# State-space stage of a four-layer kernel: sixteen copies of the B and C rows, C's row asked for one place sooner, and an inverse deviation by two ACT functions

## Chip, cores and metric

One core of one Trainium2 chip runs the whole kernel. The metric is the device time of one execution in microseconds, the median of three runs. TensorE's clock has two levels, 1.2 and 2.4 GHz; a profile gives the granted clock as a share of the upper one.

## What is computed

Eight sequences of 1024 tokens with 128 channels go through four layers, each followed by a residual addition and a layer normalisation: causal attention, a gated channel mix, a state-space layer, and a three-block quantised network. The change lies in the state-space layer and in the normalisation behind it:

```python
z = sigmoid(x @ Wz + bz);  x_ssm = x @ Wx + bx
Bm = x @ WB + bB;  C = x @ WC + bC            # 16 columns each
dt = softplus(x @ Wdt + bdt)
A_bar = exp(dt[..., None] * -exp(A_log))      # 16 states per channel
x_db = x_ssm[..., None] * (dt[..., None] * Bm[..., None, :])
h_t = A_bar_t * h_(t-1) + x_db_t              # over the 1024 tokens
y_t = sum_n h_t[..., n] * C_t[n]
x = layernorm(x + (y * z) @ Wout + bout)      # (r - mean) / sqrt(var + 1e-5)
```

## The kernel before, in words

The kernel has three blocks, one after the other with a barrier between: `attention_phase` (attention and channel mix), `ssm_phase` (the state-space layer, 319 to 847 us of the profiled execution) and `ffn_phase`. Inside a block each engine has its own list of instructions, and only semaphores order the engines against each other.

`ssm_phase` walks through 128 steps g. Step g belongs to batch b = g // 16 and state n = g % 16, and channels lie on the 128 partitions, the 1024 tokens along the free dimension. For each step:

- ACT makes `decays` = exp(a_n dt) (`decay`, L1253) into one of two PSUM buffers; `decay(g)` waits until scan g - 2 is done.
- POOL makes `xb` = u times row n of B (`scale_b`, L1058), into one of four buffers. It waits for the row in `bn` and for scan g - 4.
- DVE scans the tokens (`scan_state`, L1379) into one of four buffers `h`; scan g waits for the decays, for `xb`, and until the multiplication by C of step g - 4 has read its buffer.
- h is multiplied by row n of C. In the six steps `POOL_STEPS` = 0, 3, 6, 8, 11, 14 POOL does it in one piece (`times_c`, L1065), with the row in one of two buffers `cn`. In the ten other steps DVE does it in two halves (L1386), with the row that PE has spread into a PSUM bank (`spread_c`, L1119).
- PE transposes and sums the products in PSUM (`sum_states`, L1130).

Beside the steps, spread by hand over the sixteen places of a batch, the engines make the next batch's projections (dt, u, z, B, C), and gate, project and normalise the batch before: `gate_y` (L1392), `add_x2` (L1397), `make_u` (L1405), `sum_up` and `aggregate` (L1412, L1418) on DVE; `add_dt` (L1070) and `inverse_std` (L1074 to L1081) on POOL; `normalise` (L1304), `soften` (L1280, L1284) and `gate` (L1293) on ACT.

A row of B or C must stand on all 128 partitions. The projections leave the 32 rows in `rows32`, one row to a partition. `write_rows` (L123) sends the first 22 of them (16 of B, and the six of C that POOL uses) to the DRAM tensor `rows_bc` of shape (2, 22, COPIES, 1024), each row COPIES times, with COPIES = 8; for batch b + 1 this is issued at place n = 12 of batch b. `spread_row` (L1024) reads one row back to 128 partitions: its source has the shape [COPIES, 128 // COPIES, 1024], where the middle dimension repeats the same copy. So a read is 128 packets of 4 KB (512 KB), and a write is 22 x 8 packets (704 KB). SP issues all of these DMAs on one queue, in the order of this loop (L1038 to L1048):

```python
if n == 0 and b: sp.wait_ge(rows_written, 16 * (b + 1))
read_b(g)                                   # waits for scale_b(g - 4)
if n == 12 and b + 1 < BATCH: write_rows(...)
if g >= 5 and (g - 5) % N in POOL_STEPS: read_c(g - 5)   # waits for the C row two before
```

POOL's loop over g does `scale_b(g + 3)`, then `times_c(g - 1)` if g - 1 is a POOL step, then the side work of the place. `inverse_std` on POOL is four instructions on 128 x 8 numbers, the second one a power with exponent -0.5 (L1077), run once for each batch at place n = 6; `inverse_std_x2` (L1085 to L1091) does the same once, in batch 0, for a normalisation left over from the stage before.

Of the kernel before, what the change touches and what calls it, by code (L numbers as in the profile page):

```python
# [8 lines left out]
ALU = mybir.AluOpType  # L9
ACT = mybir.ActivationFunctionType  # L10
# [57 lines left out]

BLOCKS, RANK, LINEARS = 3, 32, 6
K3 = 3 * 2 * N  # L70
COPIES = 8
STEPS = BATCH * N


# [872 lines left out]
def ssm_phase(nc, d, keep):  # L947

    with ExitStack() as ctx:
# [16 lines left out]
        bn, cn, xb = sb("bn", [P, DEEP, T]), sb("cn", [P, 2, T]), sb("xb", [P, DEEP, T])  # L966
        h, hc = sb("h", [P, 4, T]), sb("hc", [P, 4, T])
        stats, mv = sb("s_stats", [P, CH, 6]), sb("s_mv", [P, CH, 2])
        var_eps, rstd, shift = sb("s_var_eps", [P, CH]), sb("s_rstd", [P, CH]), sb("s_shift", [P, CH])
        l_stats, l_mv = sb("l_stats", [P, CH, 6]), sb("l_mv", [P, CH, 2])  # L970
        l_var_eps, l_rstd, l_shift = sb("l_var_eps", [P, CH]), sb("l_rstd", [P, CH]), sb("l_shift", [P, CH])
        decays = ps("decays", 2 * T)

        minus_made = sem("minus_made")
        bn_in = [sem(f"bn_in{k}") for k in range(DEEP)]
        cn_in = [sem(f"cn_in{k}") for k in range(2)]
        a_ready = sem("a_ready")
# [43 lines left out]
        @block.sync  # L1021
        def _(sp):
            def spread_row(row, dst):
                return sp.dma_start(dst, row.unsqueeze(1).broadcast_to([COPIES, P // COPIES, T]))  # L1024

            def read_b(g):
                b, n = divmod(g, N)
                wait(sp, xb_ready, g - DEEP + 1)
                spread_row(d["rows_bc"][b % 2, n], bn[:, g % DEEP, :]).then_inc(bn_in[g % DEEP], 16)

            def read_c(g):
                b, n = divmod(g, N)
                k = pool_count(g)
                wait(sp, hc_pool, k - 1)
                spread_row(d["rows_bc"][b % 2, N + C_ROW[n]], cn[:, k % 2, :]).then_inc(cn_in[k % 2], 16)

            sp.wait_ge(rows_written, 16)
            for g in range(STEPS + 5):  # L1038
                b, n = divmod(g, N)
                if g < STEPS:  # L1040
                    if n == 0 and b:
                        sp.wait_ge(rows_written, 16 * (b + 1))
                    read_b(g)
                    if n == 12 and b + 1 < BATCH:
                        wait(sp, hc_pool, len(POOL_STEPS) * b)
                        write_rows(sp, pr, d["rows_bc"], b + 1)
                if g >= 5 and (g - 5) % N in POOL_STEPS:
                    read_c(g - 5)  # L1048

        @block.gpsimd  # L1050
        def _(pool):
# [17 lines left out]
                pool.wait_ge(relu_done, 2 * b + 2)  # L1069
                pool.tensor_tensor(dt[:, (b + 1) % 2], dt[:, (b + 1) % 2], mag[:], ALU.add).then_inc(dt_ready, 1)  # L1070

            def inverse_std(o):
                pool.wait_ge(mv_ready, CH * o + CH)
                pool.tensor_scalar(var_eps[:], mv[:, :, 1], 1.0, EPS, ALU.mult, ALU.add).then_inc(veps_ready, 1)  # L1074
                pool.wait_ge(veps_ready, o + 1)
                wait(pool, x3_ready, CH * o)
                pool.tensor_tensor(rstd[:], var_eps[:], out.minus_half[:], ALU.pow).then_inc(rstd_ready, 1)  # L1077
                pool.wait_ge(rstd_ready, o + 1)
                pool.tensor_tensor(shift[:], mv[:, :, 0], rstd[:], ALU.mult).then_inc(shift_part, 1)
                pool.wait_ge(shift_part, 2 * o + 1)  # L1080
                pool.tensor_scalar(shift[:], shift[:], -1.0, 0.0, ALU.mult, ALU.add).then_inc(shift_part, 1)  # L1081

            def inverse_std_x2():
                pool.wait_ge(l_mv_ready, CH)
                pool.tensor_scalar(l_var_eps[:], l_mv[:, :, 1], 1.0, EPS, ALU.mult, ALU.add).then_inc(l_veps_ready, 1)  # L1085
                pool.wait_ge(l_veps_ready, 1)
                pool.tensor_tensor(l_rstd[:], l_var_eps[:], out.minus_half[:], ALU.pow).then_inc(l_rstd_ready, 1)
                pool.wait_ge(l_rstd_ready, 1)
                pool.tensor_tensor(l_shift[:], l_mv[:, :, 0], l_rstd[:], ALU.mult).then_inc(l_shift_part, 1)
                pool.wait_ge(l_shift_part, 1)  # L1090
                pool.tensor_scalar(l_shift[:], l_shift[:], -1.0, 0.0, ALU.mult, ALU.add).then_inc(l_shift_part, 1)  # L1091

            pool.memset(out.minus_half[:], -0.5).then_inc(minus_made, 1)
            pool.wait_ge(minus_made, 1)
            for g in range(DEEP - 1):
                scale_b(g)
            for g in range(STEPS + 1):
                b, n = divmod(g, N)
                if g + DEEP - 1 < STEPS:
                    scale_b(g + DEEP - 1)  # L1100
                if g and (g - 1) % N in POOL_STEPS:
                    times_c(g - 1)
                if n == 6 and 2 <= b < BATCH:
                    inverse_std(b - 2)
                if n == 8 and b < BATCH - 1:
                    add_dt(b)
                if n == 10 and b == 0:
                    inverse_std_x2()
                if n == 12 and b == BATCH - 1:
                    inverse_std(b - 1)  # L1110

        @block.tensor
        def _(pe):
# [133 lines left out]
        def _(act):  # L1247
# [48 lines left out]
            def copy_yz(o, f):  # L1296
                act.wait_ge(yzT_half, 2 * o + f + 1)
                wait(act, out_raw, 2 * o)
                act.activation(yzT[:, half(f)], side, ACT.Copy).then_inc(yzT_copied, 1)

            def normalise(o, cs):
                act.wait_ge(shift_part, 2 * o + 2)
                for c in cs:
                    act.activation(x_all[:, o, c, :], res[:, o % 2, c, :], ACT.Identity, scale=rstd[:, c:c + 1],  # L1304
                                   bias=shift[:, c:c + 1]).then_inc(x3_ready, 1)
# [24 lines left out]
            def after_decay(b, n):  # L1330
                if b < BATCH - 1:
                    if n == 0:
                        copy_x2(b, 0)
                    elif n == 1:
                        split_bc(b, 0, 0)
                    elif n == 2:
                        split_bc(b, 0, 2)
                    elif n == 3:
                        split_bc(b, 1, 1)
                    elif n == 4:  # L1340
                        split_dt(b, 0)
                    elif n == 6:
                        soften(b)
                    elif n == 7:
                        soften_more(b)
                    elif n == 12:
                        copy_z(b, 0)
                    elif n == 13:
                        gate(b)
                if n == 5 and b:  # L1350
                    copy_yz(b - 1, 0)
                if 8 <= n < 12 and b >= 2:
                    normalise(b - 2, range(2 * n - 16, 2 * n - 14))
                if b == 0 and n in (11, 14):
                    normalise_x2(range(HC * (n == 14), HC * (n == 14) + HC))
                if b == BATCH - 1 and 13 <= n:
                    normalise(b - 1, THIRDS[n - 13])

            act.preload_act_table_set("natural_log_exp_and_others")
            decay(0)  # L1360
            decay(1)
            for g in range(STEPS):
# [472 lines left out]
```

## Time and profile before

| what | us |
|---|---|
| median of three runs (lowest, highest) | 1023.31 (1009.85, 1026.16) |
| the profiled execution's own time | 1016.64 |
| its span, first to last instruction | 1014.8 |
| attention block, to the first instruction of `ssm_phase` | 319.3 |
| `ssm_phase` | 319.3 to 847.0 |
| first scan of batches 0 to 7 starts at | 329.0, 421.7, 494.5, 552.6, 610.6, 668.6, 726.7, 784.9 |
| `ffn_phase` | 847.0 to 1014.8 |

The profile covers one execution. The busy time of an engine is the time in which at least one of its instructions ran. In the table of stages each engine has its busy microseconds with the number of instructions in brackets, then the granted clock, the mean busy share of the core's 16 DMA engines, and the GB/s that they moved. A wait is put down to the last thing that released it; "issue" is idle time for which the profile shows no releaser.

### The profile page before, as it was taken

What the parts mean: (1) busy time and instruction counts of PE and PEld (TensorE: products, weight loads), DVE (VectorE), ACT (ScalarE), POOL (GpSimd) and SP (SyncE); (2) the same over time, 40 slices, a digit from 0 to 9 for tenths busy, and PEclk for the clock granted to TensorE, in tenths of its full rate; (3) what the DMA queues carried; (4) which work ended last, traced back from release to release, by engine and by line L of the source; (5) the groups of instructions that cost most, each with busy time, mean ns of one, the idle gap of its engine ahead of it and who ended that gap; (6) DMA issues with size and microseconds to landing.
All of it is one profiled execution on the core that took longest, in us unless ns stands there. A gap on an engine that the chain in (4) does not pass through costs nothing. (4 is left out here: it accounts for less than half of the span.)

```text
span 1014.8 us, 14051 instructions
## 1 busy us (share of the span) xinstructions
PE 773.6 (76%) x4492; PEld 582.8 (57%) x4492; DVE 751.0 (74%) x1375; ACT 519.7 (51%) x808; POOL 659.2 (65%) x545
## 2 busy tenths in 40 slices
PE   6899999999953254657777767777776768999985
PEld 5787778778822133435545544655545546778764
DVE  3467767776755474558999898998989996777774
ACT  3444444434343251634566666566576344566666
POOL 0224523443341555588999999999999993666766
PEclk9999999999976576557787988778798669999998
DMA  4000000000011555555555555555555540001102
GB/s 113 22 1 23 21 21 0 21 21 0 0 29 47 125 132 137 128 195 213 206 209 204 213 203 207 210 205 213 205 213 203 206 177 1 1 22 32 32 21 63
DMA packets 45608, 108.88 MB, mean 107 GB/s; under 512 B 3502, under 2 KB 21297, under 8 KB 45556
## 3 DMA queue, kind: packets, MB, share of 16 engines
q1 hardware_dynamic: 45556, 108.23, 30.2%
q8 instruction: 27, 0.44, 0.2%
q14 instruction: 25, 0.20, 0.1%
HBM read 98.26 MB, written 9.96 MB: 107 GB/s over the span
## 5 line engine op out<-in xcount | busy, mean ns | idle before, releaser
L1379 DVE TENSOR_TENSOR_SCAN h_sb<-decays,xb_sb 128x1024 f32<-128x1024 f32 x128 | 292.2, 2283 | 49.1 <-POOL hc_sb L1065 33.9
L1058 POOL TENSOR_TENSOR xb_sb<-u_sb,bn_sb 128x1024 f32<-128x1024 f32 x128 | 299.1, 2356 | 24.4 <-DMA bn_sb<-rows_bc 18.4
L1130 PE MATMUL y<-ident_sb,hc_sb 128*128 128x128 f32 x1024 | 181.9, 339 | 40.1 <-POOL hc_sb L1065 40.1
L1253 ACT ACTIVATE decays<-dt_sb,a_neg_sb 128x1024 f32<-128x1024 f32 x128 | 142.4, 1113 | 117.3 <-DVE h_sb L1379 117.2
L1130 PEld LDWEIGHTS y<-ident_sb,hc_sb 128*128 128x128 f32 x1024 | 162.4, 179 | 67.0 <-POOL hc_sb L1065 45.9
L1065 POOL TENSOR_TENSOR hc_sb<-h_sb,cn_sb 128x1024 f32<-128x1024 f32 x48 | 112.9, 2352 | 53.1 <-issue 31.4
L1119 PE MATMUL side<-bc_sb,pick_sb 96*128 96x512 bf16 x160 | 77.3, 483 | 82.4 <-DVE hc_sb L1386 82.4
L1386 DVE TENSOR_TENSOR hc_sb<-h_sb,side 128x512 f32<-128x512 f32 x160 | 107.1, 669 | 32.5 <-issue 16.2
L1119 PEld LDWEIGHTS side<-bc_sb,pick_sb 96*128 96x128 bf16 x160 | 17.0, 106 | 127.0 <-DVE hc_sb L1386 121.0
L727 ACT ACTIVATE probs_sb<-score,negmax_sb 128x128 f32<-128x128 f32 (+3 forms) x64 | 47.4, 740 | 78.5 <-DVE negmax_sb L758 78.3
L509 POOL TENSOR_SCALAR var_eps_sb<-mv_sb 128x8 f32<-128x8 f32 x15 | 4.1, 275 | 126.3 <-DVE mv_sb L814 125.7
L606 PE MATMUL pv<-val_sb,probsT_sb 128*128 128x128 f32 x576 | 78.5, 281 | 5.4 <-ACT probsT_sb L736 4.2
L606 PEld LDWEIGHTS pv<-val_sb,probsT_sb 128*128 128x128 f32 x576 | 69.8, 191 | 13.8 <-ACT probsT_sb L736 8.8
L758 DVE TENSOR_REDUCE negmax_sb<-score 128x1 f32<-128x128 f32 (+3 forms) x64 | 48.2, 754 | 22.7 <-PE score L587 21.9
L584 PE MATMUL score<-kT_sb,xT_sb 128*128 128x512 f32 (+3 forms) x160 | 58.3, 470 | 4.0 <-DVE val_sb L882 4.0
L1569 POOL TENSOR_TENSOR f_rstd_sb<-f_var_eps_sb,f_minus_half_sb 128x4 f32<-128x4 f32 x48 | 48.5, 1011 | 4.0
L598 PE MATMUL turn<-ident_sb,probs_sb 128*128 128x128 f32 x288 | 42.4, 274 | 0.6
L766 DVE SCALAR_TENSOR_TENSOR att_sb<-pv,rinv_sb,xx_sb 128x128 f32<-128x128 f32 x64 | 22.2, 347 | 27.4 <-PE pv L606 25.1
L1567 POOL TENSOR_SCALAR f_var_eps_sb<-f_ss_sb 128x4 f32<-128x4 f32 x48 | 9.3, 193 | 48.4 <-DVE f_ss_sb L1736 47.5
L497 POOL TENSOR_TENSOR diff_sb<-x1T_sb 128x1024 f32<-128x1024 f32 x8 | 15.1, 1889 | 38.3 <-ACT x1T_sb L694 38.3
L584 PEld LDWEIGHTS score<-kT_sb,xT_sb 128*128 128x128 f32 x160 | 27.0, 193 | 20.7 <-issue 14.8
L1736 DVE TENSOR_REDUCE f_ss_sb<-sq_sb 128x4 f32<-128x512 f32 x48 | 32.6, 678 | 8.0 <-ACT sq_sb L1683 7.6
(224 smaller groups left out, 1648.3 us busy)
## 6 DMA issues: line engine op xcount, KB each, us to landing
bn_sb<-rows_bc SPq DMA_DIRECT2D x128, 512.0 KB
cn_sb<-rows_bc SPq DMA_DIRECT2D x48, 512.0 KB
rows_bc<-rows_f_sb SPq DMA_DIRECT2D x8, 704.0 KB
xin_sb<-L_attn_x SPq DMA_DIRECT2D x8, 512.0 KB, 3.6
out<-out_sb SPq DMA_DIRECT2D x16, 256.0 KB, 2.2
q_sb<-q SPq DMA_DIRECT2D x1, 384.0 KB
scale_sb<-scale SPq DMA_DIRECT2D x1, 384.0 KB
lora_a_sb<-lora_a SPq DMA_DIRECT2D x1, 96.0 KB
```

Source lines behind the costliest of these rows:

```text
L584: pe.matmul(s[:, lo:hi], xT[:, chunk(q)], kT[:, lo:hi], start=True, stop=True)
L606: mm = pe.matmul(pv[:, 0:P], probsT[:, q % 2, chunk(k)], val[:, k, :], start=k == 0, stop=k == q)
L727: act.activation(probs[:, s % 2, 0:(s + 1) * P], score[s % 2][:, 0:(s + 1) * P], ACT.Exp, bias=negmax[:, s % 2:s % 2 + 1], accum_out=rowsu ...
L758: dve.tensor_reduce(negmax[:, q % 2:q % 2 + 1], score[q % 2][:, 0:(q + 1) * P], AX.X, ALU.max, negate=True).then_inc(max_found, 1)
L1058: pool.tensor_tensor(xb[:, g % DEEP, :], u[:, b % 2], bn[:, g % DEEP, :], ALU.mult).then_inc(xb_ready, 1)
L1065: pool.tensor_tensor(hc[:, g % 4, :], h[:, g % 4, :], cn[:, k % 2, :], ALU.mult).then_inc(hc_pool, 1)
L1119: pe.matmul(c_bank, pick[:, N + C_ROW[n], :], bc[:, b % 2, half(f)], start=True, stop=True).then_inc(c_ready, 1)
L1130: mm = pe.matmul(y[:, chunk(c)], hc[:, g % 4, chunk(c)], ident[:], is_transpose=True, start=n == 0 and c % HC == 0, stop=n == N - 1, skip_ ...
L1253: act.activation(decays[:, T * (g % 2):T * (g % 2) + T], dt[:, b % 2], ACT.Exp, scale=a_neg[:, n:n + 1]).then_inc(a_ready, 1)
L1379: dve.tensor_tensor_scan(h[:, g % 4, :], decays[:, T * (g % 2):T * (g % 2) + T], xb[:, g % DEEP, :], 0.0, ALU.mult, ALU.add).then_inc(scan ...
L1386: dve.tensor_tensor(hc[:, g % 4, half(f)], h[:, g % 4, half(f)], c_bank, ALU.mult).then_inc(hc_half, 1)
L1569: pool.tensor_tensor(rstd[n][:], var_eps[n][:], minus_half[:], ALU.pow).then_inc(rstd_ready, 1)
```

## The change

COPIES goes from 8 to 16, for the write and the read. SP's loop asks for a C row before the B row of the same place, and with g - 4 in place of g - 5, so each C read moves ahead of two B reads. The variance's power -0.5 leaves POOL: ACT computes exp(-0.5 ln(var + eps)) in two instructions, with eps as a bias tile that POOL fills at the start; POOL keeps the two shift instructions, one place later. Both functions lie in the table set that ACT has loaded there. The eight normalisation instructions in batch 0 and in batch 7 move to other places.

```diff
-COPIES = 8
+COPIES = 16
...
-            for g in range(STEPS + 5):
+            for g in range(STEPS + 4):
                 b, n = divmod(g, N)
+                if g >= 4 and (g - 4) % N in POOL_STEPS:
+                    read_c(g - 4)
                 if g < STEPS:
                     if n == 0 and b:
                         sp.wait_ge(rows_written, 16 * (b + 1))
...
-                if g >= 5 and (g - 5) % N in POOL_STEPS:
-                    read_c(g - 5)
...
-            def inverse_std(o):
-                pool.wait_ge(mv_ready, CH * o + CH)
-                pool.tensor_scalar(var_eps[:], mv[:, :, 1], 1.0, EPS, ALU.mult, ALU.add).then_inc(veps_ready, 1)
-                pool.wait_ge(veps_ready, o + 1)
-                wait(pool, x3_ready, CH * o)
-                pool.tensor_tensor(rstd[:], var_eps[:], out.minus_half[:], ALU.pow).then_inc(rstd_ready, 1)
+            def shift_mean(o):
                 pool.wait_ge(rstd_ready, o + 1)
                 pool.tensor_tensor(shift[:], mv[:, :, 0], rstd[:], ALU.mult).then_inc(shift_part, 1)
...
-            pool.memset(out.minus_half[:], -0.5).then_inc(minus_made, 1)
-            pool.wait_ge(minus_made, 1)
+            pool.memset(out.minus_half[:], -0.5).then_inc(consts_made, 1)
+            pool.memset(eps[:], EPS).then_inc(consts_made, 1)
...
-                if n == 6 and 2 <= b < BATCH:
-                    inverse_std(b - 2)
+                if n == 7 and 2 <= b < BATCH:
+                    shift_mean(b - 2)
...
+            def inverse_std(o):
+                act.wait_ge(mv_ready, CH * o + CH)
+                act.activation(log_var[:], mv[:, :, 1], ACT.Ln, bias=eps[:]).then_inc(veps_ready, 1)
+                act.wait_ge(veps_ready, o + 1)
+                wait(act, x3_ready, CH * o)
+                wait(act, shift_part, 2 * o)
+                act.activation(rstd[:], log_var[:], ACT.Exp, scale=-0.5).then_inc(rstd_ready, 1)
...
+                if n == 6 and b >= 2:
+                    inverse_std(b - 2)
...
-                if b == 0 and n in (11, 14):
-                    normalise_x2(range(HC * (n == 14), HC * (n == 14) + HC))
-                if b == BATCH - 1 and 13 <= n:
-                    normalise(b - 1, THIRDS[n - 13])
+                if n == 10 and b == 0:
+                    inverse_std_x2()
+                if b == 0 and n in (14, 15):
+                    normalise_x2(range(HC * (n == 15), HC * (n == 15) + HC))
+                if n == 12 and b == BATCH - 1:
+                    inverse_std(b - 1)
+                if b == BATCH - 1 and n in (14, 15):
+                    normalise(b - 1, range(HC * (n == 15), HC * (n == 15) + HC))
...
             act.preload_act_table_set("natural_log_exp_and_others")
+            act.wait_ge(consts_made, 2)
```

## Rows read from the trace of the kernel before

**Rows 1.** The page: busy share of the 16 DMA engines in tenths, in 40 slices.

```profile
DMA  4000000000011555555555555555555540001102
```

**Rows 2.** Busy times by stage: start of the block, then batches 0, 1, 2, 6, 7.

```profile
core 0: us, PE busy (x) PEld busy (x) DVE busy (x) ACT busy (x) POOL busy (x), PEclk, DMA share, GB/s
319.30:329.00 9.70, 1.09 (x4) 0.72 (x4) 0.04 (x1) 3.44 (x3) 2.45 (x2) 0.50 0.45 109
329.00:421.70 92.70, 41.81 (x151) 25.08 (x151) 49.78 (x52) 35.29 (x45) 54.07 (x27) 0.63 0.53 131
421.70:494.50 72.80, 50.99 (x216) 34.61 (x216) 52.12 (x46) 33.63 (x40) 58.22 (x26) 0.66 0.53 194
494.50:552.60 58.10, 42.74 (x216) 30.55 (x216) 53.35 (x59) 36.94 (x48) 54.83 (x27) 0.82 0.53 206
...
726.70:784.90 58.20, 41.14 (x216) 29.48 (x216) 53.46 (x59) 36.95 (x48) 54.51 (x28) 0.85 0.53 207
784.90:841.90 57.00, 38.81 (x179) 29.05 (x180) 53.62 (x69) 22.29 (x30) 53.93 (x30) 0.64 0.44 176
```

**Rows 3.** Waits of DVE from 329 to 494.5 us: total, times, longest us.

```profile
DVE h_sb L1379 <- POOL hc_sb L1065: 33.1, 7, 9.8
DVE h_sb L1379 <- POOL xb_sb L1058: 15.0, 4, 9.9
```

**Rows 4.** POOL in order of time: start us, us, what, idle before it and releaser.

```profile
326.52 2.34 POOL L1058 TENSOR_TENSOR xb_sb<-u_sb,bn_sb 128x1024 f32<-128x1024 f32 x1 [7.10 <-DMA bn_sb<-rows_bc]
330.65 2.34 POOL L1058 TENSOR_TENSOR xb_sb<-u_sb,bn_sb 128x1024 f32<-128x1024 f32 x1 [1.79 <-DMA bn_sb<-rows_bc]
...
385.33 2.34 POOL L1065 TENSOR_TENSOR hc_sb<-h_sb,cn_sb 128x1024 f32<-128x1024 f32 x1 [6.11 <-issue]
```

**Rows 5.** DMA in 341.5 to 349.9, 80 to 85, and 285 to 300 us (two lines).

```profile
DMA packets 271, 1.04 MB, mean 124 GB/s; under 512 B 16, under 2 KB 16, under 8 KB 271
...
DMA packets 1042, 0.55 MB, mean 110 GB/s; under 512 B 16, under 2 KB 1040, under 8 KB 1040
...
DMA packets 187, 0.72 MB, mean 48 GB/s; under 512 B 11, under 2 KB 11, under 8 KB 187
...
q1 hardware_dynamic: 187, 0.72, 21.6%
```

**Rows 6.** Busy times in two short stretches, columns as in rows 2.

```profile
441.90:447.00 5.10, 2.65 (x10) 2.05 (x10) 3.33 (x3) 0.00 (x0) 5.05 (x3) 0.50 0.51 206
...
13.40:15.40 2.00, 1.50 (x11) 1.27 (x11) 1.17 (x4) 0.66 (x3) 0.00 (x0) 1.00 1.01 396
```

**Rows 7.** Waits of DVE from 494.5 to 841.9 us.

```profile
DVE hc_sb L1386 <- issue: 7.7, 8, 1.2
DVE yz_sb L1392 <- PE y L1130: 5.8, 6, 1.0
DVE u_sb L1405 <- PE side L1167: 5.7, 5, 1.2
DVE res_sb L1397 <- PE side L115: 4.2, 5, 0.9
...
DVE h_sb L1379 <- POOL hc_sb L1065: 0.8, 1, 0.8
```

**Rows 8.** POOL's power from 494.5 to 552.6 us: count, busy us, mean ns, idle before.

```profile
L1077 POOL TENSOR_TENSOR s_rstd_sb<-s_var_eps_sb,s_minus_half_sb 128x8 f32<-128x8 f32 x1 | 1.6, 1647 | 0.1
```

**Rows 9.** POOL in order of time, around 535 and 637 us.

```profile
535.10 6.98 POOL L1058 TENSOR_TENSOR xb_sb<-u_sb,bn_sb 128x1024 f32<-128x1024 f32 x3
...
637.03 0.20 POOL L1074 TENSOR_SCALAR s_var_eps_sb<-s_mv_sb 128x8 f32<-128x8 f32 x1
...
639.49 2.36 POOL L1058 TENSOR_TENSOR xb_sb<-u_sb,bn_sb 128x1024 f32<-128x1024 f32 x1
```

**Rows 10.** ACT's groups: its smallest instruction (100 to 270 us), and the normalisation (494.5 to 552.6).

```profile
L727 ACT ACTIVATION_READ_ACCUMULATOR probs_sb<-score,negmax_sb 128x1 f32 x40 | 7.7, 192 | 0.0
...
L1304 ACT ACTIVATE x_all_sb<-res_sb,s_shift_sb,s_rstd_sb 128x128 f32<-128x128 f32 x8 | 3.5, 479 | 0.0
```

More of the change, by code:

```diff
@@ L968, in ssm_phase @@
         stats, mv = sb("s_stats", [P, CH, 6]), sb("s_mv", [P, CH, 2])
-        var_eps, rstd, shift = sb("s_var_eps", [P, CH]), sb("s_rstd", [P, CH]), sb("s_shift", [P, CH])
+        eps, log_var, l_log_var = sb("s_eps", [P, 1]), sb("s_log_var", [P, CH]), sb("l_log_var", [P, CH])
+        rstd, shift = sb("s_rstd", [P, CH]), sb("s_shift", [P, CH])
         l_stats, l_mv = sb("l_stats", [P, CH, 6]), sb("l_mv", [P, CH, 2])
-        l_var_eps, l_rstd, l_shift = sb("l_var_eps", [P, CH]), sb("l_rstd", [P, CH]), sb("l_shift", [P, CH])
+        l_rstd, l_shift = sb("l_rstd", [P, CH]), sb("l_shift", [P, CH])
         decays = ps("decays", 2 * T)
-        minus_made = sem("minus_made")
+        consts_made = sem("consts_made")
         bn_in = [sem(f"bn_in{k}") for k in range(DEEP)]
@@ L1081, in inverse_std, with shift_mean_x2 @@
                 pool.tensor_scalar(shift[:], shift[:], -1.0, 0.0, ALU.mult, ALU.add).then_inc(shift_part, 1)
[L1083 to L1087, printed above, removed]
+            def shift_mean_x2():
                 pool.wait_ge(l_rstd_ready, 1)
@@ L1102, in _ @@
                     times_c(g - 1)
-                if n == 6 and 2 <= b < BATCH:
-                    inverse_std(b - 2)
+                if n == 7 and 2 <= b < BATCH:
+                    shift_mean(b - 2)
                 if n == 8 and b < BATCH - 1:
                     add_dt(b)
[L1107 to L1110, printed above, removed]
+                if n == 11 and b == 0:
+                    shift_mean_x2()
+                if n == 13 and b == BATCH - 1:
+                    shift_mean(b - 1)
         @block.tensor
@@ L1299, in copy_yz, with inverse_std_x2 @@
                 act.activation(yzT[:, half(f)], side, ACT.Copy).then_inc(yzT_copied, 1)
+            def inverse_std(o):
[5 more added lines that the diff above has]
+                act.activation(rstd[:], log_var[:], ACT.Exp, scale=-0.5).then_inc(rstd_ready, 1)
+            def inverse_std_x2():
+                act.wait_ge(l_mv_ready, CH)
+                act.activation(l_log_var[:], l_mv[:, :, 1], ACT.Ln, bias=eps[:]).then_inc(l_veps_ready, 1)
+                act.wait_ge(l_veps_ready, 1)
+                act.activation(l_rstd[:], l_log_var[:], ACT.Exp, scale=-0.5).then_inc(l_rstd_ready, 1)
             def normalise(o, cs):
```

## The prediction

> **What bounds the kernel now.** I read the page first. Its DMA row stands at 4 in the first slice, near zero through the attention block, and then at a flat 5 through the whole state-space block [rows 1]. Nothing else on the page is flat like that, and a level that never moves while the work does looks like a limit. So I asked for busy times by stage [rows 2]. The DMA share is 0.53 in batches 0 to 6, yet the bytes moved are not constant: 131 GB/s in batch 0, 194 in batch 1, 206 to 209 from batch 2 on. Batch 0 takes 92.7 us and batch 1 takes 72.8, and every later one 58.0 to 58.2, the last 57.0 up to the end of that row. A share near one half of 16 engines that holds at either rate is what 8 engines busy all the time would give.
>
> The packet counts bear this out [rows 5]. In 8.4 us two reads of a row pass: 271 packets, 16 of them under 512 B, so each read closes with 8 small ones. The load of one sequence in the attention block, 1024 rows, closes with 16 small ones, and the write of the rows (176 packets) with 11. I read these closers as one for each engine that took part: 8 engines read, 11 write, 16 load.
>
> One read of 512 KB therefore takes 8.4 / 2 = 4.2 us in batch 0 (124 GB/s, [rows 5]), and 524,288 bytes / 206 GB/s = 2.55 us later [rows 6]. Eight engines share it in both cases; the single packet costs 4.2 x 8 / 128 = 0.26 us against 0.16. Why packets are slow until about 430 us the trace doesn't say.
>
> What does DVE wait for? Up to 494.5 us it waits 33.1 us for POOL's C product and 15.0 us for POOL's `xb`, 48.1 us in all [rows 3]. POOL in turn sits idle for rows: its first B products start at 326.52 and 330.65 us, 4.13 us apart, each released by a DMA, and before the C product at 385.33 it idles 6.11 us with no releaser shown [rows 4], which I put down to the C row as well. So batches 0 and 1 run at the pace of the reads. From batch 2 on this is different, and that is the main choice of this prediction. DVE is busy for 53.35 of 58.1 us [rows 2], and what it waits for is PE: 7.7 + 5.8 + 5.7 + 4.2 = 23.4 us in the six batches, some 3.9 us each, against 0.8 us in total for POOL [rows 7]. 53.35 + 3.9 is 57.3 of the 58.1 us. From batch 2 on, DVE with PE's answers sets the pace, although DMA engines and POOL are both nearly full.
>
> **The change part by part.** The sum is made against the profiled execution's own 1016.64 us, which lies 6.7 below the median of the three runs, 1023.31.
>
> *Sixteen copies, the reads.* Source and destination now both offer 16 parts. Per engine a read is 8 packets in place of 16. At the packet times above that is 8 x 0.26 = 2.1 us, or 8 x 0.16 = 1.3 us. That 16 engines can move over 206 GB/s at all is shown by the weights' load at the start, 396 GB/s at a share of 1.01 [rows 6]. Bounds: a read gets no faster than 1.3 us, and could stay at 4.2 if the slowness of batch 0 is not the engines' own. I take 2.1 us, the slow packet, because the very first read of the block is already slow and after the change the queue often starts afresh. For DVE it makes no difference which of the two it is: 22 reads are 46 us or 28 us in a batch of 58.
>
> The Trainium skill has a rule for this ("DMA: Bandwidth & Descriptors", in "Why a DMA increments its semaphore by 16 and not by 1"): a copy is spread over the largest number of engines, at most 16, that divides the slowest dimension of both sides. By that rule 8 copies give 8 engines, 22 rows give 11, and 16 copies give 16. The trace agrees, with 8, 11 and 16 closing packets [rows 5].
>
> *Sixteen copies, the writes.* 352 packets in place of 176, still over 11 engines, as the 22 rows are the outer dimension. The first write had 21.6% of 16 engines in 15 us [rows 5]: 0.216 x 16 x 15 / 11 = 4.7 us, so it now takes 9.4 us. Seven are issued in this block, at place 12. Behind each stands the B read of place 13. Between the issue of that read's predecessor and its use POOL has four B products, two C products and `add_dt`, at 2.31 us from start to start (three take 6.98 us, [rows 9]): 7 x 2.31 = 16.2 us. The write, the read behind it and some 2 us to land need 9.4 + 2.1 + 2 = 13.5 us. So it is covered, by 2.7 us; with slower packets each write could cost DVE a few microseconds, 7 x 3 = 21 us at the worst I count. The wait for `rows_written` at place 0 comes four steps, some 14 us, after the issue, also covered. The first write lies under the attention block's last 30 us. DMA work of one batch on one engine: 22 x 2.1 + 9.4 = 55.6 us, just below 58.
>
> *C's row sooner.* Each C read goes ahead of two B reads. It waits for the C product two before, which in POOL's order is done at about the time that releases the B read in front of it, so SP is not held. The row then has five B products, over 11 us, in place of three. The B read behind it lands one read, 2.1 us, later, with 7 us of POOL's work to cover it. Counted at nothing beyond the gain of the reads; with slow reads it would itself matter in batches 0 and 1, where POOL waited for C.
>
> *The inverse deviation.* POOL's four instructions run from 637.03 to the next product at 639.49, 2.46 us [rows 9], of which the power is 1.65 [rows 8]. It keeps about 0.5, and so sheds 2 us in each of seven batches. ACT gains two instructions on 128 x 8. The trace has no such instruction there; the nearest are 0.19 us for one column and 0.48 us for 128 [rows 10]. I take 0.25 each, with the wait between them 0.7 us a batch. ACT is busy for 36.94 of 58.1 us, and POOL for 54.83 [rows 2]; DVE waited for neither, so I count 0 from batch 2 on. If POOL's `shift_mean` must wait for ACT, that is at most 1 us in POOL's 4 us of slack. Bounds: 2 us lost or won a batch. POOL's whole batch becomes 23 x 2.31 + 0.5 = 53.6 us.
>
> *The sum.* The start of the block (9.7 us up to the first scan) loses half of one slow read: 9.7 - 2.1 = 7.6. Batch 0 comes out of the reads' grip and is then POOL's: 53.6 us, plus about 2.4 until the first C product has freed scan 4, 56. Batch 1 has nearly all of DVE's side work: 57, one below the later ones, as two small pieces of it begin with batch 2. Batches 2 to 6 stay at their 290.4 (494.5 to 784.9), and the last with the drain of the block at 62.1 - 0.8, the one wait for POOL. Together 7.6 + 56 + 57 + 290.4 + 61.3 = 472.3, against 527.7 before: 55.4 us less. 1016.6 - 55.4 = 961.2, so **961 us**. Behind the block nothing changes. I compare it with the median as it stands; the spread of the runs shown, 16 us, may well be the length of the slow stretch, which the change would remove.
>
> **The rivals.**
>
> *A. The steady batches get faster too (10%).* For it: DMA share and POOL are full there, and a PE that waits less for POOL's products would answer DVE sooner. Against: DVE's waits name POOL for 0.8 us in 347 [rows 7]. With 2.5 us off each of five batches: 961 - 12.5 = 948 us.
>
> *B. The doubled write or ACT's additions hold DVE (8%).* 3 us in each of seven batches gives 961 + 21 = 982 us, still faster.
>
> *C. The reads stay as slow as they are, or still use 8 engines (8%).* If what is slow in batch 0 lies behind the engines (in the memory) and lasts as long as now, batches 0 and 1 keep their 165.5 us, and only the start and some C waits improve: 1016.6 - 55.4 + 52.5 = 1014 us. No change within 2%. If the copies did not spread, the doubled writes on top would add some 10 us.
>
> *D. Slower: sixteen readers disturb each other (7%).* They fetch 16 neighbouring copies in step, and rows now lie 64 KB apart in place of 32. One batch on the DMA engines costs 22 t + 9.4 us, with t the time of a read. The block as it is averages 515 / 8 = 64.4 us a batch, so the point from which this loses is t = (64.4 - 9.4) / 22 = 2.5 us. If t stayed at 4.2 through all batches, as total throughput does not grow with more readers (124 GB/s, [rows 5]), a batch would be 102 us and the kernel 1016.6 + 8 x (102 - 64.4) = 1317 us; at t = 3, 1016.6 + 8 x (75.4 - 64.4) = 1105 us. For it: packets already differ by 0.26 to 0.16 us with nothing else changed. Against: 16 engines reach 396 GB/s on the weights [rows 6], and the later reads are fast with the same addresses. The Trainium skill warns of such a thing in the same page's table "Latency and other measured facts", for row pitches that are large powers of two: 207 GB/s at 512 KiB, 164 at 2 MiB. By those figures a pitch of 64 KB is harmless, and no run here shows more.
>
> **How the numbers follow.** Forecast 67%, A 10%, B 8%, C 8%, D 7%. The range reaches over A and B: down to 946 (A and a little), up to 990 (B with a slower batch 0 besides), and leaves C and D out. A measurement of this kernel tells about 2% from no change. Faster by over 2%: forecast, A and B, 0.85; within 2%: C, 0.08; slower by over 2%: D, 0.07.
>
> **What would show it.** Right: the DMA share is no longer flat at 5 but near 3, with the same bytes; a read closes with 16 small packets; batches 0 and 1 take 55 to 58 us; the DMA and POOL waits of DVE up to 494.5 us, 48.1 us, are nearly gone; from batch 2 on the period is still 58 and DVE's waits name PE; the power is gone from POOL, and ACT has two instructions of under 0.3 us. Wrong: a steady period under 56 (then POOL or DMA had set it after all), POOL idle before B products behind each write (the write is not covered), or packets above 0.31 us at 16 engines (2.5 / 8: then D has begun).

## The result and the profile after

The changed kernel takes 969.74 us (median of five runs, 968.91 to 974.80), the one before 1022.95 beside it (five runs, 1006.29 to 1026.16). The ratio is 0.957, 95% interval 0.952 to 0.963: 4.3% faster. The forecast of 961 was 9 us low, and the time lies inside its range. The profiled execution of the changed kernel took 974.80 us (span 973.0), the slowest of its five. Against the profiled 1016.64 of before that is 41.8 us less, while the medians differ by 53.2.

The page of the changed kernel: the DMA engines' share and GB/s in 40 slices, its packets, the groups of POOL's B product and DVE's scan (last column: idle time before them, and its main releaser), and the two kinds of row read (median us from issue to landing at the end).

```profile
DMA  4000000000002798999899899999989800010111
GB/s 117 2 22 23 22 0 22 22 10 12 0 0 61 167 252 218 219 236 231 211 220 229 217 224 235 224 221 220 223 222 223 207 22 1 1 33 23 34 33 54
DMA packets 48424, 114.65 MB, mean 118 GB/s; under 512 B 4910, under 2 KB 22705, under 8 KB 48372
...
L1059 POOL TENSOR_TENSOR xb_sb<-u_sb,bn_sb 128x1024 f32<-128x1024 f32 x128 | 299.4, 2355 | 37.6 <-DVE h_sb L1392 30.8
L1392 DVE TENSOR_TENSOR_SCAN h_sb<-decays,xb_sb 128x1024 f32<-128x1024 f32 x128 | 291.9, 2281 | 9.5 <-POOL xb_sb L1059 7.9
...
bn_sb<-rows_bc SPq DMA_DIRECT2D x128, 512.0 KB, 6.8
```

The flat 5 of [rows 1] is gone, and a 9 stands there, not the 3 that the forecast named. What took over is visible in the two groups: POOL's B product now waits for DVE's scan (30.8 of 37.6 us idle), where before it had waited for rows (18.4 of 24.4 us). The scan waits 9.5 us in the whole block.

Busy times by stage, columns as in rows 2: start of the block, then batches 0, 1, 2, 3, 6 and 7 up to the end of its last window.

```profile
322.50:329.40 6.90, 1.09 (x4) 0.71 (x4) 0.00 (x0) 3.44 (x3) 2.48 (x3) 0.50 0.83 198
329.40:392.90 63.50, 40.95 (x151) 24.13 (x151) 49.52 (x52) 32.58 (x40) 56.75 (x27) 0.63 0.97 237
392.90:448.80 55.90, 39.01 (x216) 27.22 (x216) 51.76 (x47) 36.27 (x47) 53.38 (x24) 0.90 0.94 229
448.80:509.10 60.30, 44.01 (x216) 31.16 (x216) 53.24 (x59) 37.23 (x50) 53.70 (x26) 0.81 0.88 217
509.10:567.10 58.00, 42.73 (x216) 30.53 (x216) 53.26 (x58) 37.25 (x50) 53.75 (x26) 0.82 0.93 225
683.20:741.20 58.00, 42.76 (x216) 30.60 (x216) 53.24 (x59) 37.23 (x50) 53.74 (x26) 0.82 0.94 225
741.20:796.90 55.70, 37.82 (x177) 28.07 (x178) 53.00 (x68) 24.55 (x37) 46.42 (x24) 0.65 0.63 148
```

Beside [rows 2]: batch 0 fell from 92.7 to 63.5 us and batch 1 from 72.8 to 55.9. Together that is 46.1 us less. The steady period is 58.0 us, as before (58.0 to 58.2), with DVE busy for 53.25 us of it (53.35 before), though the DMA engines now stand at a share of 0.93 and not 0.53.

Waits of DVE in the changed kernel, from 322 to 510 us (total, times, longest), where [rows 3] had 33.1 + 15.0 us for POOL:

```profile
DVE hc_sb L1399 <- PE side L1111: 12.2, 6, 3.8
DVE h_sb L1392 <- POOL xb_sb L1059: 7.9, 2, 7.2
...
DVE h_sb L1392 <- POOL hc_sb L1066: 1.6, 1, 1.6
```

Only 9.5 us of the 48.1 are left, and 7.2 of these are the wait for the very first product, before the first scan (that one wait was 9.9 of the 48.1). The list is now headed by waits for PE's spread of a C row, 12.2 us.

The DMA count of four reads, from 345.5 to 354.3 us:

```profile
DMA packets 579, 2.11 MB, mean 240 GB/s; under 512 B 64, under 2 KB 64, under 8 KB 579
```

64 small closing packets over four reads: 16 each, where [rows 5] had 8. And 8.8 / 4 = 2.2 us a read, where it was 4.2.

### The profile page after: what moved, and what is told of

The parts are those of the page before. It is cut to its first block and busy times, and to the rows that moved or that the text cites. A ratio compares the mean times of both kernels' runs of the same rounds, so it can differ in the third digit from the quotient of the medians.

```text
span 973.0 us, 14051 instructions
## 1 busy us (share of the span) xinstructions
PE 769.4 (79%) x4492; PEld 579.2 (60%) x4492; DVE 750.1 (77%) x1375; ACT 522.3 (54%) x824; POOL 644.0 (66%) x530
## 5 line engine op out<-in xcount | busy, mean ns | idle before, releaser
L1059 POOL TENSOR_TENSOR xb_sb<-u_sb,bn_sb 128x1024 f32<-128x1024 f32 x128 | 299.4, 2355 | 37.6 <-DVE h_sb L1392 30.8
L1122 PE MATMUL y<-ident_sb,hc_sb 128*128 128x128 f32 x1024 | 178.5, 335 | 3.5 <-POOL hc_sb L1066 2.3
```

Source lines behind the costliest of these rows:

```text
L1059: pool.tensor_tensor(xb[:, g % DEEP, :], u[:, b % 2], bn[:, g % DEEP, :], ALU.mult).then_inc(xb_ready, 1)
L1122: mm = pe.matmul(y[:, chunk(c)], hc[:, g % 4, chunk(c)], ident[:], is_transpose=True, start=n == 0 and c % HC == 0, stop=n == N - 1, skip_ ...
```

## The experiments

Each kernel was compared with runs of the kernel before on the same chip, whose median was 1020 to 1025 us. A ratio stands with its interval where one was formed. "Batches" are the periods from first scan to first scan.

**Which part of the change gives the gain.** The kernel before with one constant changed:

```diff
-COPIES = 8
+COPIES = 16
```

> The kernel before with COPIES = 16 and nothing else. Theory S (the number of engines that share a read set batches 0 and 1, DVE with PE sets the later ones): the whole gain comes with this part, 967 to 978 us, batch 0 at 62 to 66 us, batch 1 at 56 to 58, DMA share above 0.85 in the block. Rival C (the C row asked for sooner carries a good part, since DVE waited 33.1 us for C products): this kernel keeps part of those waits and ends at 985 to 1005 us.

Measured: 973.01 us (969.49 to 974.60), ratio 0.952 [0.944, 0.960]. Batches 0 and 1 take 62.0 and 57.9 us, the later ones 58.0. This part alone gives all of it.

The changed kernel with that constant back at 8, so with the two other parts only:

```diff
-COPIES = 16
+COPIES = 8
```

> The changed kernel with COPIES = 8: C sooner and the inverse deviation on ACT, reads still on 8 engines. Theory S: reads stay at 4.2 us in a slow stretch and 2.55 after it, so it stays near the kernel before, 1005 to 1023 us. Rival C: 975 to 1000 us. Rival P (POOL's relief of 2 us a batch matters): some 14 us below before, 1005 to 1010, with a steady period of 56 in place of 58.

Measured: 1026.15 us (1013.84 to 1028.90), ratio 1.003 [0.999, 1.008]. Batches 90.9 and 72.5, then 60.2, 58.0 for three and 61.4. The waits of DVE from 331 to 495 us, and below them POOL's from 319 to 495:

```profile
DVE h_sb L1392 <- POOL hc_sb L1066: 34.0, 6, 7.8
DVE h_sb L1392 <- POOL xb_sb L1059: 14.8, 4, 9.7
```

```profile
POOL xb_sb L1059 <- DMA bn_sb<-rows_bc: 60.5, 19, 6.9
```

DVE's 48.8 us are the 48.1 of [rows 3] again. Asking for C earlier moves POOL's wait: now all of it, 60.5 us, is for B rows, where the kernel before had 18.4 us for B rows and 32.7 us ahead of C products (12.2 for C rows and 20.5 with no releaser shown). This queue, which serves too slowly there, isn't helped by another order.

The changed kernel with the C reads in their old place:

```diff
-            for g in range(STEPS + 4):
+            for g in range(STEPS + 5):
...
-                if g >= 4 and (g - 4) % N in POOL_STEPS:
-                    read_c(g - 4)
...
+                if g >= 5 and (g - 5) % N in POOL_STEPS:
+                    read_c(g - 5)
```

> The changed kernel with the C reads issued where they were before. Theory S: the C row now has over 6 us to spare where it is used (it idled POOL for 6 us before), and two reads of 2.2 us later still leave some: 967 to 974 us, steady period 58.0. Rival C: POOL idles before C products again and it ends at 980 us or more.

Measured: 971.52 us (969.83 to 974.45), ratio 0.952 [0.944, 0.959]; batches 62.7, 55.5, 57.8, 58.0. The place of the C read is worth nothing with fast reads; with slow reads it and the power together were worth nothing either.

The changed kernel with the power back on POOL (the four instructions as before but one place later, ACT's two removed, the normalisations left in their new places; the same for the one in batch 0, not shown):

```diff
+                pool.tensor_scalar(log_var[:], mv[:, :, 1], 1.0, EPS, ALU.mult, ALU.add).then_inc(veps_ready, 1)
...
+                pool.tensor_tensor(rstd[:], log_var[:], out.minus_half[:], ALU.pow).then_inc(rstd_ready, 1)
...
-                act.activation(log_var[:], mv[:, :, 1], ACT.Ln, bias=eps[:]).then_inc(veps_ready, 1)
...
-                act.activation(rstd[:], log_var[:], ACT.Exp, scale=-0.5).then_inc(rstd_ready, 1)
...
```

> The changed kernel with the variance's power back on POOL (1.65 us each, some 2 us a batch). Theory S: POOL has over 4 us of slack in 58, so 967 to 973 us and a steady period of 58.0. Rival P: 2 us in each of seven batches more, 982 to 986 us and a steady period of 60.

Measured: 970.40 us (969.57 to 971.75), ratio 0.950 [0.943, 0.958]. One steady batch of it, columns as in rows 2:

```profile
504.70:562.70 58.00, 42.73 (x216) 30.55 (x216) 53.27 (x59) 36.87 (x48) 55.53 (x28) 0.82 0.95 224
```

POOL is busy for 1.8 us more than in the changed kernel (55.53 against 53.75), and the batch is 58.00 long all the same: POOL had the slack, and the power only used it up.

**Copies or engines?** The change doubles two things at once, the copies and the engines that read. The changed kernel, with 8 copies and the repeated dimension put outermost in the source:

```diff
-COPIES = 16
+COPIES = 8
...
-                return sp.dma_start(dst, row.unsqueeze(1).broadcast_to([COPIES, P // COPIES, T]))
+                return sp.dma_start(dst, row.unsqueeze(0).broadcast_to([P // COPIES, COPIES, T]))
```

> The changed kernel with 8 copies stored, but the read's source written as [16, 8, 1024] (outer dimension 16, copies inside): 16 engines, 8 copies, writes of 704 KB as before. Theory S (engines count, not copies): 966 to 973 us, each read closes with 16 small packets, about 2.2 us. Rival M (the copies matter, readers of the same bytes disturb each other): reads of 3 us and more, 990 to 1100 us.

Measured: 970.41 us (969.41 to 973.48). Batches 59.2, 57.6, 58.0. The outermost dimension is now 16 long, and the reads are as fast as with 16 copies, with half the bytes written.

The other way round, 16 copies read as 8 x 2 x 8:

```diff
-                return sp.dma_start(dst, row.unsqueeze(1).broadcast_to([COPIES, P // COPIES, T]))
+                return sp.dma_start(dst, row.rearrange("(a b) t -> a b t", a=8).unsqueeze(2).broadcast_to([8, 2, 8, T]))
```

> The changed kernel with 16 copies stored and read through a source of [8, 2, 8, 1024]: all 16 copies, 8 engines, writes of 1408 KB. Theory S: no gain, 1015 to 1045 us, since reads stay at 4.2 to 2.55 us and the writes cost the 8 engines twice as much. Rival M: about 970 us.

Measured: 971.57 us (970.24 to 971.76), and it isn't what was meant. The DMA count from 340 to 345 us:

```profile
DMA packets 319, 1.18 MB, mean 235 GB/s; under 512 B 32, under 2 KB 32, under 8 KB 319
```

319 - 32 = 287 packets of data are 2.2 reads of 128, and 32 closers are 16 for each: the two neighbouring dimensions of contiguous copies, 8 and 2, acted as one of 16. So this is the changed kernel once more, and tells nothing of the question. In its place, 16 copies written and the first 8 read:

```diff
-                return sp.dma_start(dst, row.unsqueeze(1).broadcast_to([COPIES, P // COPIES, T]))
+                return sp.dma_start(dst, row[0:8].unsqueeze(1).broadcast_to([8, 16, T]))
```

> The changed kernel, 16 copies written, but each read takes the first 8 of them through a source of [8, 16, 1024]. Theory S (engines count): 8 closing packets a read, DMA share near 0.53, batches 0 and 1 at 80 us and more, 1015 to 1045 us as the writes load the 8 engines twice as much. Rival M (what is stored counts): about 970 us.

Measured: 1044.87 us (1038.54 to 1050.50), ratio 1.027 [1.018, 1.036]: slower than before, beyond the noise, though not surely by more than 2%. Its DMA slices; its DMA count over two reads, from 345.5 to 353.9; one later batch, columns as in rows 2; and POOL's wait from 486.3 to 806.2, each in a fence:

```profile
DMA  3000000000022555555555555555555540001102
```

```profile
DMA packets 272, 1.05 MB, mean 125 GB/s; under 512 B 16, under 2 KB 16, under 8 KB 272
```

```profile
486.30:550.10 63.80, 46.48 (x216) 31.56 (x216) 53.39 (x58) 37.28 (x50) 53.84 (x26) 0.74 0.54 205
```

```profile
POOL xb_sb L1059 <- DMA bn_sb<-rows_bc: 37.2, 30, 3.0
```

Eight closers a read, the flat 5, and a first batch of 89.8 us: the old pace, with 16 copies in memory. It also shows what the doubled write costs when eight engines read: every batch after the first is 62.5 to 64.9 us, as POOL waits for B rows there too, 37.2 us in five batches. The remark under rival C, that the doubled writes would add some 10 us if the copies did not spread, was too low: it is about 24 against the kernel before, and 19 against the changed kernel with eight copies (1026.15), which differs from this one only in the number of copies written.

Then no copies at all. The changed kernel with COPIES = 1 and the repeated dimension outermost:

```diff
-COPIES = 16
+COPIES = 1
...
-                return sp.dma_start(dst, row.unsqueeze(1).broadcast_to([COPIES, P // COPIES, T]))
+                return sp.dma_start(dst, row.unsqueeze(0).broadcast_to([P // COPIES, COPIES, T]))
```

> The changed kernel with one copy stored and read with an outer dimension of 128: 16 engines all fetch the same 4 KB. Writes are 88 KB. Theory S: 964 to 973 us, as the steady period is DVE's. Rival M: this is its hardest case; reads of 4 us and more, and 1050 to 1320 us.

Measured: 966.83 us (966.17 to 970.32). Batches 60.5, 57.8, 58.0. A steady stretch of 58 us:

```profile
600.00:658.00 58.00, 42.74 (x216) 30.56 (x216) 53.24 (x59) 37.24 (x50) 53.74 (x26) 0.82 0.58 201
```

All 16 engines fetch the same 4 KB, the hardest case for the theory that readers of one address disturb each other, and their packets are the shorter for it: a share of 0.58 where the changed kernel has 0.93. Still the batch is 58.00: the DMA engines don't bound it, at 0.58 or at the 0.95 of the kernel with the power on POOL.

The same on the kernel before, where with one copy the old source [1, 128, 1024] has its outermost dimension of more than one part at 128:

```diff
-COPIES = 8
+COPIES = 1
```

> The kernel before with COPIES = 1 and nothing else; the source then is [1, 128, 1024], so by what the packet counts of the earlier runs show the read should be on 16 engines, and the write is 88 KB. Theory S: 965 to 972 us, as the changed kernel, with a DMA share near 0.35. Rival M or C: above 985 us.

Measured: 966.71 us (965.08 to 970.31), ratio 0.948 [0.941, 0.955]. Its DMA slices and its B read:

```profile
DMA  4000000000000564656565555665556500010101
...
bn_sb<-rows_bc SPq DMA_DIRECT2D x128, 512.0 KB, 4.0
```

A read lands 4.0 us after its issue, where the changed kernel has 6.8, and a write is 22 x 4 KB in place of 1408 KB. Note the trap in the first line: it is a 5 again, but not flat, and with 16 closers a read (363 in such a stretch of 58 us with 22 reads and a write). A 5 means 8 engines only where it doesn't move.

Last, whether the exact pitch of 4 KB between copies is what slows 16 readers. The changed kernel with 64 unused numbers behind each copy:

```diff
-    sp.dma_start(rows_bc[b % 2], pr.rows32[0:ROWS].unsqueeze(1).broadcast_to([ROWS, COPIES, T])).then_inc(
+    sp.dma_start(rows_bc[b % 2, :, :, 0:T], pr.rows32[0:ROWS].unsqueeze(1).broadcast_to([ROWS, COPIES, T])).then_inc(
...
-                return sp.dma_start(dst, row.unsqueeze(1).broadcast_to([COPIES, P // COPIES, T]))
+                return sp.dma_start(dst, row[:, 0:T].unsqueeze(1).broadcast_to([COPIES, P // COPIES, T]))
...
-    dram["rows_bc"] = nc.dram_tensor("rows_bc", (2, ROWS, COPIES, T), F32, kind="Internal").ap()
+    dram["rows_bc"] = nc.dram_tensor("rows_bc", (2, ROWS, COPIES, T + 64), F32, kind="Internal").ap()
```

> The changed kernel, 16 copies on 16 engines, with each copy padded by 256 B in DRAM, so that copies lie 4352 B apart in place of 4096. One copy read by 16 engines gave reads of 4.2 us from issue to landing and a DMA share near 0.55 in the block, against 6.8 us and over 0.9 with 16 copies. Theory A (copies at a distance of exactly 4 KB disturb each other): the share falls to 0.5 to 0.65, reads land after 4 to 5 us, time 966 to 970 us. Rival N (any distinct copies do, or the number of distinct addresses counts): share above 0.85, reads at 6 to 7 us, time 969 to 975 us. Neither moves the steady period from 58.0 us.

Measured: 972.10 us (969.53 to 972.75). Batches 63.0, 55.5, 57.8, 58.0. A steady stretch:

```profile
600.00:658.00 58.00, 42.71 (x218) 30.53 (x217) 53.26 (x58) 37.28 (x49) 53.76 (x26) 0.82 0.92 226
```

The share stays at 0.92: this padding of 256 bytes changes nothing.

**What sets the steady 58 us.** The changed kernel, where DVE computes the statistics of each residual a second time into a tile that nobody reads (work is added, nothing left out):

```diff
+        spare = sb("s_spare", [P, CH, 6])
...
+                for c in range(HC * f, HC * f + HC):
+                    dve.bn_stats(spare[:, c, :], res[:, o % 2, c, :])
```

> The changed kernel with DVE's statistics of the residual computed twice (the second time into a spare tile), 4 + 4 instructions, some 1.6 us of DVE in each of seven batches. Theory S (DVE with PE sets the steady period): period 59.6 in place of 58.0 and 969.7 + 11 = 981 us. Rival Q (DMA at a share of 0.93, or POOL, sets it): period 58.0 and 970 us.

Measured: 989.88 us (989.35 to 993.10). The steady period is 61.4 us, not the 59.6 expected. One batch of it, and in a second fence two of the groups in that stretch (busy us, mean ns of one, idle before):

```profile
634.20:695.60 61.40, 43.66 (x216) 30.89 (x216) 54.70 (x66) 37.23 (x50) 53.71 (x26) 0.81 0.86 212
```

```profile
L1428 DVE BATCH_NORM_STATS2 s_spare_sb<-res_sb 128x6 f32<-128x128 f32 x8 | 1.7, 273 | 0.0
...
L1406 DVE TENSOR_TENSOR yz_sb<-y,z_sb 128x1024 f32<-128x1024 f32 x1 | 1.2, 1223 | 1.8 <-PE y L1123 1.8
```

The additions are 1.7 us of work; DVE's busy time grew by 1.45 us and the period by 3.4. POOL, ACT and the DMA engines have the same work and more room, so the pace is DVE's, as the forecast has it. The rest are longer waits: 1.8 us in place of 1.0 for the gate's `y` from PE, and 2.7 in place of 1.25 us before the product by C, for which the profile shows no releaser (in the program it waits for nothing but DVE's own scan and PE). So it is the loop from DVE to PE and back that sets the pace, not DVE alone, and this edit on DVE cost twice its own length.

**What lengthens batch 0.** The changed kernel with twelve unused matmuls at the head of PE's list, so that PE works before the first scan:

```diff
+WARM = 12
...
+            for k in range(WARM):
+                pe.matmul(y[:, half(k % 2)], ident[:], x_all[:, 0, 0:HC, :].rearrange("p c d -> p (c d)"), start=True, stop=True)
```

> The changed kernel with 12 matmuls (128x512) at the head of PE's list in this block, into the bank of y before its first use (extra work whose result is overwritten). In the changed kernel batch 0 took 63.4 us and DVE waited some 9 us in it for PE at the clock's lower level. Theory K (the idle barrier leaves TensorE at its lower clock and that is what makes batch 0 long): the granted clock rises before 343 us, batch 0 takes 56 to 59 us, 963 to 967 us. Rival L (the low clock comes from PE's light use in the first steps and returns at once, or batch 0 is long for another reason): batch 0 at 60 to 66 us, 968 to 975 us.

Measured: 971.19 us (969.85 to 972.05), ratio 0.953 [0.946, 0.960]; batch 0 is 61.8 us. Two windows of it, columns as in rows 2:

```profile
330.00:340.00 10.00, 7.51 (x24) 3.24 (x22) 7.20 (x5) 4.57 (x6) 8.29 (x4) 1.00 1.05 240
340.00:350.00 10.00, 7.61 (x23) 4.30 (x24) 6.00 (x5) 5.14 (x7) 10.00 (x6) 0.52 1.04 239
```

The granted clock was 1.00, the upper level, for the first of these windows and 0.52, nearly all at the lower, in the next, just where DVE waits for PE's spread; PE was busy for 7.5 and 7.6 of the ten microseconds. In the changed kernel it was 0.50 in both. DVE's wait stayed: 11.0 us, against 10.4 in the changed kernel up to 392 us. So the clock at the block's start isn't shown to be the cause, nor cleared of it.

## Why the prediction was right, and where it was off

The sum of the forecast against the profiled executions, in us:

| term | forecast | measured |
|---|---|---|
| attention block, to the start at 319.3 | unchanged | +3.2 |
| start of the block to the first scan | 7.6 | 6.9 |
| batch 0 | 56 | 63.5 |
| batch 1 | 57 | 55.9 |
| batches 2 to 6 | 290.4 | 292.4 |
| last batch and drain | 61.3 | 63.3 |
| `ffn_phase` | 167.8 | 168.5 |

The differences add up to 13.6, and 961.2 + 13.6 is the 974.8 of that execution.

*Eight engines bound the reads, and only in batches 0 and 1.* Right, and shown from four sides: the constant alone gives everything, the rest of the change nothing, 16 copies on eight engines lose, and eight copies on 16 engines win. The Trainium skill's rule, "DMA: Bandwidth & Descriptors" in "Why a DMA increments its semaphore by 16 and not by 1", is borne out by 8 and 16 closing packets in these runs; it doesn't ask how many copies lie in memory.

*The read at 2.1 us.* Right: 2.2. The slow packet was the one to take, and not only at the start: with 16 engines and 16 copies a packet costs 0.264 us from 345 to 425 us and 0.272 from 560 to 740 (worked out as in the last section), where with eight engines it fell to 0.166.

*The writes covered, C sooner at nothing, the inverse deviation at nothing.* All three right by the runs above. The page of the changed kernel has no wait of POOL behind a write that DVE saw. One remark beside it was wrong: that with slow reads the earlier C read "would itself matter in batches 0 and 1". DVE's wait was 48.8 us with it and 48.1 without.

ACT's two instructions in the changed kernel, in order of time, and POOL's next one:

```profile
539.35 0.29 ACT L1295 ACTIVATE s_log_var_sb<-s_mv_sb,s_eps_sb 128x8 f32<-128x8 f32 x1
539.67 0.21 ACT L1299 ACTIVATE s_rstd_sb<-s_log_var_sb 128x8 f32<-128x8 f32 x1
```

```profile
539.96 0.20 POOL L1075 TENSOR_TENSOR s_shift_sb<-s_mv_sb,s_rstd_sb 128x8 f32<-128x8 f32 x1 [0.32 <-ACT s_rstd_sb L1299]
```

0.53 us from start to end, where 0.7 was taken, and POOL waits 0.32 us for it.

*Steady batches unchanged at 58.* Right, for the reason given. The waits of DVE in the changed kernel from 509.1 to 741.2, four batches, name PE and no row and no POOL. The first line names nothing, here as in [rows 7], where the forecast counted its 7.7 us as PE's; the trace alone doesn't show that. In the program this product by C waits for DVE's own scan and for PE only, which bears the forecast out:

```profile
DVE hc_sb L1399 <- issue: 5.0, 4, 1.2
DVE u_sb L1418 <- PE side L1159: 4.8, 4, 1.2
DVE yz_sb L1405 <- PE y L1122: 4.0, 4, 1.0
DVE res_sb L1410 <- PE side L115: 3.7, 4, 0.9
```

So rival A falls, and B with it: no batch grew by the writes. C falls with the 16 closers and the read of 2.2 us. The mechanism of rival D, readers that disturb each other, exists in part: a packet at 16 engines on 8 or 16 copies costs 0.26 to 0.28 us in the steady batches, where it was 0.166. But a read of 2.2 us stays under its point of 2.5. (The 515 us behind that point are 518.0 by the table of times before, which leaves it at 2.5.)

*Batch 0 at 56.* This is the term that was mis-sized, by 7.5 us, the largest of the differences. The forecast took batch 0 out of the reads' grip and gave it to POOL, "53.6 us, plus about 2.4". But POOL's own length was not what came next (it was busy for 56.75 of the 63.5 us). The view behind [rows 3], the waits of DVE in the kernel before from 329 to 494.5 us, had a third line that the forecast didn't use:

```profile
DVE hc_sb L1386 <- PE side L1119: 12.4, 5, 3.8
```

The sum of these waits for PE hardly changed: 12.2 us from 322 to 510 us in the changed kernel. But they didn't stay in place. In batch 0 they were 5.8 us and are now 10.4; in batch 1 they were 6.6 us and are now 1.8. So part of batch 0's 10.4 us could be read before, and the rest appeared only with the faster reads. In batch 0 DVE's 49.5 us of work, these 10.4 us and 3.5 us of smaller waits are the whole of it, 63.4 of 63.5. DVE in batch 0 of the changed kernel, and PE there and in a steady batch:

```profile
349.64 0.69 DVE L1399 TENSOR_TENSOR hc_sb<-h_sb,side 128x512 f32<-128x512 f32 x1 [3.84 <-PE side L1111]
...
355.04 0.69 DVE L1399 TENSOR_TENSOR hc_sb<-h_sb,side 128x512 f32<-128x512 f32 x1 [2.51 <-PE side L1111]
...
358.46 0.69 DVE L1399 TENSOR_TENSOR hc_sb<-h_sb,side 128x512 f32<-128x512 f32 x1 [2.73 <-PE side L1111]
```

```profile
343.43 1.97 PE L1122 MATMUL y<-ident_sb,hc_sb 128*128 128x128 f32 x8 [2.33 <-POOL hc_sb L1066]
...
352.43 2.07 PE L1151 MATMUL side<-x2T_sb,w_dt_sb 128*128 128x512 f32 x2 [0.77 <-ACT bc_sb L1260]
...
517.10 1.10 PE L1138 MATMUL side<-x2T_sb,w_bc_sb 128*96 128x512 f32 x2 [0.69 <-ACT x2T_sb L1250]
```

Two matmuls of 128x512 take 2.07 us at a granted clock of 0.50, the lower level of 1.2 GHz, and 1.10 at 0.99, close to the upper (the pair of the first one's own line, L1151, takes 1.13 at 528 us), and PE's spread stands behind them in its list. Three waits of 2.5 to 3.8 us make up 9 of the 10.4 us; before the first of them PE had itself waited 2.33 us for POOL's C product.

Batch 0 is 59.2 to 63.5 us in all the kernels whose reads use 16 engines, and never 56. Side by side, these runs show two things that go with its length. One is the number of copies. At a granted clock of 0.50 in its first 30 us it is 62.4 to 63.5 us with 16 copies, and 60.5 and 60.7 with one; at 0.70 to 0.74 it is 61.8 and 62.0 with 16, and 59.2 with eight. So fewer copies go with 2 to 3 us less. POOL's waits for rows explain that only in part: after its first product it waits another 2.5 us for B rows with 16 copies in the changed kernel, 2.2 with eight, and not at all with one. The other is that clock, with about 1 us among the kernels with 16 copies. Both together still leave 59.2, not 56. What the rest comes from stays open.

*The last batch and its drain at 61.3.* A second term of the same kind, 2.0 us too small, and not an accident of one execution. From the last scan's start to the end of the block it is 11.2 us in the changed kernel, at a granted clock of 0.58, and 11.2 or 11.3 in the ten other kernels with fast reads, at 0.57 or 0.58; in the kernel before it was 8.7 at 0.93. The last batch up to that scan is 1.3 us shorter than before (52.1 against 53.4). PE's last transposes, before and after:

```profile
843.95 2.79 PE L1130 MATMUL y<-ident_sb,hc_sb 128*128 128x128 f32 x24
```

```profile
800.24 4.03 PE L1122 MATMUL y<-ident_sb,hc_sb 128*128 128x128 f32 x24
```

Why the lower clock falls there now, no run shows.

*The rest of the sum.* The 3.2 us of the attention block don't come from the longer write under it: the kernel with the power on POOL has the same write and starts the state-space block at 319.2, like the kernel before at 319.3. The other twelve kernels, the changed one among them, start it between 321.9 and 322.7, with eight copies and with one too; the attention code is the same in all, and what decides isn't shown. The 2.0 us of batches 2 to 6 are batch 2's 60.3, and of this one execution: in the other kernels with fast reads and nothing added on DVE that batch is 57.7 to 58.0.

*The DMA share near 3.* Wrong, and against the forecast's own numbers: it has 55.6 us of DMA work on one engine in a batch of 58 and would have had to say above 0.9. Even with packets as short as before it would not have fallen: the same 22 reads at 0.166 us a packet are a share of 0.50, with the writes on top.

## What to carry to other kernels

Read the number of engines of a DMA from its small closing packets and from a share that holds still while GB/s change; then look at the outermost dimension of its source. To fan one row out to 128 partitions no copies are needed: one copy, with the repeated dimension outermost, took all 16 engines and had the shortest reads, and one constant in the kernel before gave the whole gain, 966.71 us. When a stage leaves the grip of one resource, the next engine's busy time is not its new length. Add up all lines in the waits of the engine that sets its end as well, and take away only those that name that resource. That is a second estimate and no more: here DVE's waits for POOL inside batch 0 are 30.2 us (the 9.9 before the first scan lie outside it) and in batch 1 8.0, which gives 92.7 - 30.2 = 62.5 us for batch 0 (63.5 measured) but 72.8 - 8.0 = 64.8 for batch 1 (55.9 measured), because the waits for PE moved too.

## What the runs showed of the hardware that was not expected

The time of one 4-KB packet on its engine, worked out from a steady stretch as share x 16 x length / packets without the closers: in the changed kernel from 560 to 740 us 0.931 x 16 x 180 / (10990 - 1128) = 0.272 us. In the same way it is 0.166 for 8 engines on 8 copies, 0.280 for 16 engines on 8 copies and 0.187 for 16 engines on one copy. The last two differ in the number of copies alone (and so in the bytes written). From 612 to 628 us, where no write runs, it is 0.299 and 0.198. So with 16 engines it is the distinct copies that cost, not the writes, and one address for all is cheap. Padding each copy by 256 bytes left 0.270. What does this stays open; only that small padding was tried.

That two neighbouring dimensions of contiguous copies, 8 and 2, act as one of 16 was not expected either: the shape in the code isn't always the one that picks the engines.

The two kernels with one copy have no slow stretch at the start of the block either. From 345 to 425 us a packet costs 0.192 and 0.188 us there, close to their 0.187 and 0.186 later; in the kernel before it is 0.264 in that stretch and 0.166 later. The kernel before varied between 983.55 and 1031.18 us over all its runs, and all of the faster ones stay within 6 us of their own lowest. That fits a slow stretch whose length varies and that only eight engines at the limit turn into time; no run took it apart.
